# Image 0's expert output, layer norm and token transposes moved into the last slots of the first attention

### What is the reference?

```python
h = tok(x) ; h = concat([cls, h])                       # 1025 tokens x 128
h = h + attn0(layernorm(h))                             # 8 heads of 64, post norm with gamma, beta
h = h + experts(layernorm(h))                           # product-key look-up, below
h = h + attn1(layernorm(h))                             # one head of 128, one row masked
h = h + routed_gqa(layernorm(h))

def experts(x):
    sim = einsum(x @ W_q, keys)                         # two sides, 8 heads, 64 keys
    sx, sy = top_k(sim[0], 16), top_k(sim[1], 16)
    scores, idx = top_k(sx[:, None] + sy[None, :], 16)
    hid = gelu(x . down[idx])                           # exact gelu
    return (softmax(scores) * hid) @ up[idx]

def attn1(x):
    QK = (x @ K[0]) @ (x @ K[1]).T
    c0 = argmin(QK.sum(axis=2)[0])                      # chosen by the batch's first image
    A = softmax(QK / 8) ; A[:, c0, :] = 0
    return A @ (x @ K[2])
```

### Which lines change?

The gelu of image 0 moves into slot 101 of the stream. Image 0's expert weights, their transposes, the expert output, its addition to `h`, the layer norm and the token transposes move into slots 126 to 143, as three new kinds of jobs ("e", "u", "y", three of each, a group each). The statistics use buffers of their own, laid over `xin`. The similarities of tile 12 also become jobs of the stream. After the stream, TensorE starts with the projections of the second attention; VectorE does the look-up of tile 12, then image 1's last post norm with the first row maximum of the second attention and the marking of tile 12 between its steps. The tokens of group 5 are transposed in step 1 of the second attention.

```diff
+TOKENS_STEP = 1
+GELU_SLOT = 101
+OWN_WEIGHTS = 126
+OWN_WEIGHTS_T = (127, 128, 129)
+OWN_EXPERTS = (130, 132, 133)
+OWN_ADDS = (131, 133, 134)
+OWN_RSTD = 135
+OWN_NORM = (140, 141, 142)
+OWN_TOKENS = (141, 142, 143)
...
-        jobs += [(s, 2, "s", 0, 2 * lt + side) for lt in range(LOOKS_IN) for side in range(2)
+        for kind, slots in (("e", OWN_WEIGHTS_T), ("u", OWN_EXPERTS), ("y", OWN_TOKENS)):
+            if s in slots:
+                jobs.append((s, 2, kind, 0, slots.index(s)))
+        jobs += [(s, 2, "s", 0, 2 * lt + side) for lt in range(LOOKS_IN + 1) for side in range(2)
...
 # ScalarE
+                    if kind == "e":
+                        act.wait_ge(own_wexpT_ps, c + 1)
+                        copy(xnT[0:NCAND, CH * c:CH * (c + 1)],
+                             ps[0:NCAND, 7 * BANK:7 * BANK + CH]).then_inc(own_wexpT_sb, 1)
+                        return
...
+                    if kind == "y":
+                        act.wait_ge(xnT_ps[2], c + 1)
+                        copy(xnT[:, CH * c:CH * (c + 1)], ps[:, 7 * BANK:7 * BANK + CH]).then_inc(xnT_ready[2], 1)
...
+                    if s == GELU_SLOT:
+                        gelu(0)
...
-            gelu(0)
-            weights_T(1)
             second_projections()
-            look_tokens(GROUPS - 1)
             look_and_attend()
...
 # VectorE
+            def own_step(s, place):
+                if s == OWN_WEIGHTS and place == 0:
+                    expert_weights(1)
+                elif s in OWN_ADDS and place == 0:
+                    c = OWN_ADDS.index(s)
+                    tiles = h[:, 3 * c:3 * c + 3, :].rearrange("p t d -> p (t d)")
+                    dve.wait_ge(own_eout_ps, c + 1)
+                    nc.vector.tensor_tensor(tiles, ps[0:T, 7 * BANK:7 * BANK + 3 * D], tiles,
+                                            ALU.add).then_inc(own_added, 1)
+                elif s - 1 in OWN_ADDS and place == 1:
+                    c = OWN_ADDS.index(s - 1)
+                    dve.wait_ge(own_added, c + 1)
+                    for t in range(3 * c, 3 * c + 3):
+                        last = nc.vector.bn_stats(own_stats[:, t, :], h[:, t, :])
+                    own_done[0] = counted(last)
+                elif 0 <= 3 * (s - OWN_RSTD) + place - 2 < RSTD_STEPS:
+                    dve.wait_ge(dve_seq, own_done[0])
+                    own_done[0] = counted(own_rstd_step(3 * (s - OWN_RSTD) + place - 2))
+                elif s in OWN_NORM and place == 0:
+                    c = OWN_NORM.index(s)
+                    dve.wait_ge(dve_seq, own_done[0])
+                    for t in range(3 * c, 3 * c + 3):
+                        last = nc.vector.tensor_scalar(y[:, t, :], h[:, t, :], mv_h[:, t, 0:1], rst_h[:, 0, t:t + 1],
+                                                       ALU.subtract, ALU.mult)
+                    last.then_inc(xn_ready[2], 1)
...
+            def last_post_steps():
+                best_of_tile(LOOKS_IN)
+                for k in range(POST_STEPS):
+                    post_step(GROUPS - 1, k)
+                    if k == 8:
+                        attend_max(0)
+                    if 14 <= k < 30 and k % 4 == 2:
+                        mark_best(LOOKS_IN, k // 4 - 3)
...
             stream()
-            expert_weights(1)
-            for k in range(POST_STEPS):
-                post_step(GROUPS - 1, k)
-            dve.wait_ge(eout_ps, 1)
-            link(nc.vector.tensor_tensor(wide(h), banks(3, 3, T, 3 * D), wide(h), ALU.add))
-            rstd_of(h, LN_EPS)
-            normalise(y, h).then_inc(xn_ready[2], 1)
-            nc.vector.tensor_copy(mv_h[:], mv[:])
-            link(nc.vector.tensor_copy(rst_h[:], rst[:, 0:1, :]))
+            last_post_steps()
             look_and_attend()
...
 # TensorE
+                def own_job(kind, c):
+                    tiles = range(3 * c, 3 * c + 3)
+                    first = 7 * BANK
+                    if kind == "e":
+                        pe_.wait_ge(wexp_ready, 1)
+                        for t in tiles:
+                            last = nc.tensor.transpose(ps[0:NCAND, first + T * (t % 3):first + T * (t % 3 + 1)],
+                                                       wexp[:, 0, t, :], ident[0:T, 0:T])
+                        last.then_inc(own_wexpT_ps, 1)
+                    elif kind == "u":
+                        pe_.wait_ge(own_wexpT_sb, c + 1)
+                        for t in tiles:
+                            last = mm(ps[0:T, first + D * (t % 3):first + D * (t % 3 + 1)],
+                                      xnT[0:NCAND, T * t:T * (t + 1)], w_up[:])
+                        last.then_inc(own_eout_ps, 1)
+                    else:
+                        pe_.wait_ge(xn_ready[2], c + 1)
+                        for t in tiles:
+                            last = nc.tensor.transpose(ps[:, first + T * (t % 3):first + T * (t % 3 + 1)],
+                                                       y[:, t, :], ident[0:T, 0:T])
+                        last.then_inc(xnT_ps[2], 1)
...
             def second_projections():
+                pe_.wait_ge(xnT_ready[2], NC)
...
             stream()
-            expert_output(1)
-            normed_T(2, 0)
             second_projections()
```

More of the change, by code:

```diff
@@ L334, in vit_kernel @@
         xinT = ring[0:F, 0, :]
+        spare = xin[:].rearrange("p t f -> p (t f)")
+        own_stats = spare[:, 0:6 * NT].rearrange("p (t n) -> p t n", t=NT)
+        own_rst = spare[:, 6 * NT:10 * NT].rearrange("p (i t) -> p i t", i=4)
         small = sb("small", [128, 64])
@@ L466, in vit_kernel @@
         eout_ps = signal("eout_ps")
+        own_wexpT_ps = signal("own_wexpT_ps")
+        own_wexpT_sb = signal("own_wexpT_sb")
+        own_eout_ps = signal("own_eout_ps")
+        own_added = signal("own_added")
         q1_ps = signal("q1_ps")
@@ L856, in high_part @@
                         return look_hidden(c)
+                    if kind == "e":
[3 more added lines that the diff above has]
+                        return
+                    if kind == "u":
+                        return
+                    if kind == "y":
+                        act.wait_ge(xnT_ps[2], c + 1)
+                        copy(xnT[:, CH * c:CH * (c + 1)], ps[:, 7 * BANK:7 * BANK + CH]).then_inc(xnT_ready[2], 1)
+                        return
                     if kind == "w":
@@ L915, in stream @@
                         look_exp(t)
+                    if s == GELU_SLOT:
+                        gelu(0)
             def second_projections():
-                normed_T(2, xnT, 0)
                 act.wait_ge(q1_ps, 1)
@@ L928, in look_and_attend @@
             def look_and_attend():
-                sims_out(LOOKS)
-                sims_out(LOOKS + 1)
                 left = TILES - LOOKS_IN
@@ L950, in look_and_attend @@
                         sims_out(LOOKS + 2 * s + 3)
+                    if s == TOKENS_STEP:
+                        look_tokens(GROUPS - 1)
                     if s == HIDDEN_STEP:
@@ L1007, in _ @@
             stream()
-            gelu(0)
-            weights_T(1)
             second_projections()
-            look_tokens(GROUPS - 1)
             look_and_attend()
             gelu(1)
-            weights_T(2)
+            weights_T(1)
             act.wait_ge(q1_ps, 4)
@@ L1119, in beside_stream, with own_rstd_step @@
                     nc.vector.tensor_tensor(xn[:], xn[:], over_tiles(bo_t), ALU.add)
+            def own_rstd_step(step):
+                r = rst_h[:, 0, :]
+                a, c, v = (own_rst[:, i, :] for i in range(3))
+                if step == 0:
+                    for t in range(NT):
+                        last = nc.vector.bn_aggr(mv_h[:, t, :], own_stats[:, t, :])
+                    return last
+                if step == 1:
+                    return nc.vector.tensor_scalar_add(v, mv_h[:, :, 1], LN_EPS)
+                if step == 2:
+                    return nc.vector.tensor_scalar(r.bitcast(I32), v.bitcast(I32), -0.5, 1597463007.0,
+                                                   ALU.mult, ALU.add)
+                if step % 3 == 0:
+                    return nc.vector.tensor_tensor(a, r, r, ALU.mult)
+                if step % 3 == 1:
+                    return nc.vector.scalar_tensor_tensor(c, a, -0.5, v, ALU.mult, ALU.mult)
+                return nc.vector.scalar_tensor_tensor(r, c, 1.5, r, ALU.add, ALU.mult)
@@ L1121, in post_step @@
+            own_done = [0]
             def post_step(g, k):
@@ L1189, in stream @@
                         post_step(g, k)
+                    own_step(s, 0)
                     beside_stream(s)
@@ L1206, in stream @@
                         post_step(g, k)
+                    own_step(s, 1)
                     if s < STREAM:
@@ L1219, in stream @@
                         post_step(g, k)
+                    own_step(s, 2)
             def best_of_side(n, half):
@@ L1310, in expert_weights, with attend_max @@
```

(44 more changed lines are left out.)

### Where does the old version spend its time?

One profiled execution on the slowest core, in us unless ns is written; L12 is line 12 of the kernel. 1 busy time (PEld: TensorE's weight loads), 2 busy tenths in 40 slices (PEclk: granted clock), 3 DMA queues, 4 the chain that ended last, 5 costly groups with the idle time before them and its releaser, 6 DMA issues. The chain is left out here.

```text
span 1132.5 us, 17199 instructions; the slowest of 8 cores (1123.4 to 1132.5 us)
## 1 busy us (share of the span) xinstructions
PE 947.8 (84%) x5316; PEld 704.6 (62%) x5316; DVE 824.4 (73%) x3498; ACT 698.2 (62%) x1102; POOL 202.6 (18%) x296
## 2 busy tenths in 40 slices
PE   2589999999989999999889989756567276999986
PEld 2468888877767777777667768533345234555554
DVE  1365556667997889979999999438996579777751
ACT  0288888889877878888888879422223140445453
POOL 0000000003213233323343333202463000000000
PEclk9999999999989999999999999868779577888888
DMA  4332111111122121101111110000000100000000
GB/s 110 80 88 62 39 26 35 28 38 26 41 60 63 39 56 25 27 19 35 30 39 26 26 26 1 1 0 1 1 1 8 21 1 0 1 1 1 1 7 13
DMA packets 40697, 31.23 MB, mean 28 GB/s; under 512 B 16579, under 2 KB 40222, under 8 KB 40606
## 3 DMA queue, kind: packets, MB, share of 16 engines
q1 hardware_dynamic: 39302, 29.02, 11.4%
q10 hardware_dynamic: 1304, 1.11, 0.4%
HBM read 4.36 MB, written 0.52 MB: 4 GB/s over the span
## 5 line engine op out<-in xcount | busy, mean ns | idle before, releaser
L1550 PE MATMUL ps<-pt_whole,v_all 114*128 114x342 f32 x864 | 273.2, 452 | 0.0
L1550 PEld LDWEIGHTS ps<-pt_whole,v_all 114*128 114x128 f32 x864 | 158.6, 190 | 65.0 <-issue 0.5
L1214 DVE CUSTOM_DVE_ANT_0 rings<-rings 114x1025 f32<-114x1025 f32 x144 | 181.2, 1258 | 4.9
L892 ACT ACTIVATE rings<-rings,rowmax 114x1025 f32<-114x1025 f32 x144 | 166.3, 1155 | 28.2 <-DVE rowmax L1214 27.8
L763 ACT ACTIVATE rings<-ps 114x1026 f32<-114x1026 f32 (+1 forms) x146 | 150.0, 1028 | 49.6 <-PE ps L1550 25.3
L763 ACT ACTIVATE pt_whole<-ps 114x1026 f32<-114x1026 f32 x144 | 148.1, 1029 | 45.0 <-PE ps L1768 42.8
L1768 PEld LDWEIGHTS ps<-ident,rings 114*114 114x114 f32 x1296 | 137.5, 135 | 37.2 <-issue 21.9
L1768 PE MATMUL ps<-ident,rings 114*114 114x114 f32 x1296 | 150.7, 262 | 0.3 <-ACT pt_whole L763 0.3
L990 ACT ACTIVATE big<-ps 114x684 f32<-114x684 f32 (+1 forms) x108 | 75.5, 739 | 101.3 <-PE ps L1550 100.2
L1211 DVE TENSOR_SCALAR rings<-rings 114x1025 f32<-114x1025 f32 x144 | 103.0, 715 | 42.3 <-ACT rings L763 27.6
L1480 DVE TENSOR_REDUCE stage<-ps 114x1 f32<-114x342 f32 (+1 forms) x216 | 99.1, 508 | 34.1 <-PE ps L1550 33.9
(11 more groups left out here) (262 smaller groups left out, 1520.7 us busy)
## 6 DMA issues: line engine op xcount, KB each, us to landing
q_high<-pair_high SPq DMA_DIRECT2D x96, 85.5 KB, 2.1
q_rest<-pair_rest SPq DMA_DIRECT2D x96, 85.5 KB, 2.2
k_all<-pair_high SPq DMA_DIRECT2D x48, 85.5 KB, 2.1
k_all<-pair_rest SPq DMA_DIRECT2D x48, 85.5 KB, 2.2
base<-in_position_table SPq DMA_DIRECT2D x1, 513.0 KB
w_vo<-in_L_attn_Wv ACTq DMA_DIRECT2D x1, 512.0 KB
w_o<-in_L_attn_Wo ACTq DMA_DIRECT2D x1, 512.0 KB
routes<-in_L_ffn_W_q SPq DMA_DIRECT2D x2, 256.0 KB
```

What stands on the lines that cost most here:

```text
L892: nc.scalar.activation(mring[:, u % 3, 0:SEQ], mring[:, u % 3, 0:SEQ], ACT.Exp, bias=rowmax[:, u % UNITS:u % UNITS + 1], scale=-1.0, accum ...
L1214: nc.vector.tensor_tensor_reduce(out=mring[:, s % 3, 0:SEQ], in0=ring[:, s % 2, 0:SEQ], in1=mring[:, s % 3, 0:SEQ], scale=-1.0 / math.sqrt ...
L1550: return nc.tensor.matmul(out_, lhsT, rhs, start=start, stop=stop)
```

### How long did it take before?

| | |
|---|---|
| time, median of 3 runs | 1134.16 us (1133.33 to 1135.13) |
| profiled execution, its own time | 1134.31 us |
| its span, slowest core (2) | 1132.5 us; the cores 1123.4 to 1132.5 us |
| PE busy | 947.8 us, 84% |
| DVE busy | 824.4 us, 73% |
| ACT busy | 698.2 us, 62% |
| POOL busy | 202.6 us, 18% |
| mean granted TensorE clock, core 2 | 0.913 of full speed |

### What was predicted before the run?

VectorE was taken to bound the kernel on both sides of the seam; 34.5 us gained (29.5 + 5) less 9.5 paid back (8.5 + 1) gave 25 us less, 1134.2 - 25 = 1109 us, range 1102 to 1119.

### What happened to the run time?

Run time went down by 1.0%.

The changed kernel takes 1122.61 us (median of 4 runs, 1122.02 to 1123.63), the kernel before 1134.16 us beside it (median of 3, 1133.33 to 1135.13). The ratio is 0.9899, 95% interval 0.9879 to 0.9918: 1.0% faster, some 11.5 us, where 25 us were forecast, and outside the forecast range of 1102 to 1119 us. All times in this document are of fast runs; a fourth run of the kernel before, 1209.69 us, was slow, with the cores of one die at a lower granted clock, and is left out like the other slow ones.

The account below looks back on a forecast made before the run.

Parts of the forecast that it names:

- VectorE holds both sides of the seam: Late slots of the first attention and from tile 12's look-up on: VectorE bounds the kernel; in the seam between it mostly waits.
- the first row maximum of the second attention would be out 8 us after the last sum: Seam: projections about 6 us, copies and scores about 3; first scores some 7 us after the last sum, their maximum after 8.
- tile 13 would start 20.5 us after it: Seam: after the first maximum, VectorE has 7.5 us of norm steps and 5.06 us marking tile 12, then tile 13 starts.
- it had started 50 us after it before: Seam before the change: last sum of image 1 at 726.2 us, look-up of tile 13 at 776.1 us.
- 29.5 us were forecast: Seam: tile 13 starts about 20.5 us after the last sum and not 50, so 29.5 us less.
- the look-up of tile 12 fits into VectorE's idle time before the last sum: End of the stream: the look-up proper of tile 12 fits into VectorE's idle time before 726 us.
- 5 us more come at the next tile: Behind tile 13: the marking of tile 12, which stood there before, moves away and adds 5 us, making 34.5 us gained.
- VectorE's new work costs its own time less 0.3 us of slack in 15, 8.5 us: Late stream slots: image 0's work, about 9 us on VectorE, enters slots with 0.3 us free in 15; 8.5 us paid back.
- TensorE's 27 small products: Stream: image 0's products on TensorE run mostly beside VectorE's work; no cost was set down.
- gelu costs 1 us: Slot 101: gelu with two table loads of 1.28 us enters where ScalarE is busy 17.29 of 20 us; about 1 us.
- The strongest way to a slower kernel: Stream: nine jobs share one PSUM bank, each costing a 4.6 us slot; 41 us more, 1142 us; slower was given 0.03.
- 34.5 - 9.5 = 25 us: Whole kernel: 34.5 us gained at the seam less 9.5 us paid back in the stream, 25 us less.

### Why was the prediction right in direction and wrong in size?

The cause of the measured outcome: starting the second attention directly behind the first takes 28 us out of the seam, the path between the last sum of the first attention and the end of the second (146.2 us before, 118.0 after), and 17.5 us of that are paid back ahead of it, since the last slots of the first attention's pipeline, the stream, take 14.6 us longer and the last sum comes another 2.9 us later. The larger part of the pay-back, 9.6 of 17.5 us, came with the nine TensorE jobs for image 0, and not with VectorE's new work: with the jobs and their copies left out, and VectorE's work kept, the kernel took 1114.1 us against 1122.6; with VectorE's work left out and the jobs kept, 1118.05. That the jobs' place and order matter, and not their work alone, is shown twice: moving VectorE's addition, and its other new steps at that place, to the head of their slots gave 4.2 us of the stream back, and moving the token transposes behind the last slot gave 4.0 us, with no work taken away.

The forecast was 1109 us, range 1102 to 1119; 1122.6 us were measured. Step by step:

- That the direction is down, and that VectorE holds both sides of the seam: right. The time fell by 1.0%.
- That the first row maximum of the second attention would be out 8 us after the last sum, and tile 13 would start 20.5 us after it: right, 7.9 and 19.9 us after. That it had started 50 us after it before: misread, since the start of its second side was taken, and the first side began after 47.1 us; the whole look-up is the better measure. The row maximum behind it came 28.7 us earlier, measured from the last sum; 29.5 us were forecast. TensorE waits at most 1.2 us at a time between the last masking and the projections, where it had waited 11.3 us for image 0's norm, so these ran at full clock: the six of q and k in 3.62 us where they took 6.19 before.
- That the look-up of tile 12 fits into VectorE's idle time before the last sum: right, it lies between 734.48 us and the last sum at 744.06 us.
- That 5 us more come at the next tile, because the marking of tile 12 no longer stands there: this step failed. It took VectorE's work for the whole chain behind tile 13; but once the marking was gone from there, VectorE waited 3.4 us for the similarities of tile 14, which the marking had hidden. The row maximum behind tile 14 came 30.2 us earlier, and not 34.5. With the marking alone put back, it came 33.2 us earlier, and the second attention ended 3.4 us earlier than with the change.
- That VectorE's new work costs its own time less 0.3 us of slack in 15, 8.5 us: mis-sized. It costs 3.6 us beside the jobs and 5.4 us without them, though the left-out operations add up to 9.8 us; VectorE's busy time differed by 6.0 us in both pairs of kernels. A full stretch in one window did not mean that every microsecond put there is added to the span.
- That TensorE's 27 small products run "mostly beside it", and so cost nothing: the step that failed most. They are cheap to compute but tie three in-order engines together. The jobs cost 6.7 us in the stream and 2.9 behind it, 9.6 us. TensorE waited 4.44 us for an addition that stood late in VectorE's program, its granted clock fell to 0.84 in these slots, and VectorE waited 2.09 us for what TensorE then did late; doing the addition and VectorE's other new steps at the head of their slots took 4.2 us off the stream, with the clock at 1.00. The token jobs in the last three slots delayed the final exponential; moving them behind the stream took off 1.9 us before and 2.1 us after the last masking. 1.2 us of the first gain lie in slots 141 to 143 too, so by estimate the two explain about 4.9 of the 6.7 us; they were not run together.
- That gelu costs 1 us: slots 100 to 126 grew by 1.5 us, gelu and image 0's weight product together.
- The strongest way to a slower kernel, a slot lost for each of the nine jobs, had the right mechanism with a price of 41 us, over four times what the jobs cost.

In sum: 34.5 - 9.5 = 25 us were forecast; 28.2 - 17.5 = 10.7 us is what the traces have. 6.3 us are missing in the seam: 0.8 at tile 13, 3.5 at tile 14 (the wait in the marking's place), and 2.0 behind it, not followed up. The pay-back is 8.0 us above the forecast: 2.5 (gelu, product, similarities of tile 12) + 5.4 (VectorE's work alone) + 9.6 (the jobs) = 17.5 us, where 1 + 8.5 + 0 had been set down. That VectorE's work was set down 3 us too high hid a part of the miss.

Open: the share of each job but these; how much of the jobs' price is the wait itself and how much TensorE's lower clock behind it; the 1 us that the stream without jobs and VectorE work keeps above gelu and product was not taken apart. Image 0's norm in VectorE's idle time behind slot 143 (6.26 us there) was not tried, and the three changes that each gave time back (VectorE's new steps first, the token transposes later, the marking in its old place) were not run together.

### What carries over to other kernels?

When small jobs are moved into a full pipeline, price them by who must read their result before the next user of the same bank, and where that reader stands in its engine's program: here placing VectorE's same new work at the head of its slot took as much off the stream (4.2 us) as leaving out nearly all of that work did (3.6 us), and gave TensorE its full clock back in the slots of the additions. Moved work has to be cheap where it lands: image 0's work landed in slots where VectorE is 98% busy, and 17.5 of the 28 us won at the hand-over went there. Work that fills a wait (the marking here) looks like part of the chain; before counting it as a gain, ask what the engine will wait for once it is gone.

### What did the runs show of the hardware?

TensorE's clock differed between the two seams by what it had done before. In the windows from 740 to 760 us the granted clock was 0.64 before, where TensorE had waited for norms and copies, 11.29 us at a time, and 0.91 after, where it came straight from the stream. The six 342-column projections (two instructions each) ran at a granted clock of 0.59 before (core 2) and 1.00 after (core 4):

```profile
749.27 6.19 PE L1550 MATMUL ps<-xnT,w_a 128*128 128x342 f32 x12 [1.12 <-ACT xnT L763]
```

```profile
741.80 3.62 PE L1635 MATMUL ps<-xnT,w_a 128*128 128x342 f32 x12
```

The Trainium skill ("TensorE: Matmul & The Clock Gate", Part 1, on the clock gate) says that the default state is throttled and activity releases it, with the two levels 1.2 and 2.4 GHz. By that rule the trace agrees: full level after a busy stretch, mostly half level behind the long waits.

Some operations of VectorE and GpSimd take longer side by side than alone. Timeline after, core 4:

```profile
656.67 3.39 POOL L693 TENSOR_TENSOR stage<-top 114x128 f32<-114x128 f32 x8 [1.12 <-DVE top L1315]
...
657.74 1.23 DVE L1292 CUSTOM_DVE_ANT_0 rings<-rings 114x1025 f32<-114x1025 f32 x1
...
661.98 1.23 DVE L1292 CUSTOM_DVE_ANT_0 rings<-rings 114x1025 f32<-114x1025 f32 x1
...
666.35 0.68 DVE L1289 TENSOR_SCALAR rings<-rings 114x1025 f32<-114x1025 f32 x1
666.36 1.52 POOL L728 TENSOR_TENSOR xn<-xn,stage 114x384 f32<-114x384 f32 x1 [5.10 <-ACT stage L849]
667.06 1.91 DVE L1292 CUSTOM_DVE_ANT_0 rings<-rings 114x1025 f32<-114x1025 f32 x1
...
744.06 1.86 POOL L693 TENSOR_TENSOR stage<-top 114x128 f32<-114x128 f32 x8
```

The masking (line 1292) takes 1.23 us at 661.98 us, with GpSimd idle. At 667.06 us it starts while GpSimd's addition still runs, and takes 1.91 us. That addition had started with VectorE's comparison (line 1289) and takes 1.52 us, where the same takes 0.99 us alone at 743.07 us. At 657.74 us it is the other way round: the masking keeps its 1.23 us, and GpSimd's eight small additions take 3.39 us where they take 1.86 at 744.06 us.

The Trainium skill ("SBUF — State Buffer", SBUF: two separate sides) describes one port pair that VectorE, with two inputs from SBUF, and GpSimd hold exclusively for a whole instruction. The masking has two inputs from SBUF, and the rows agree with it in that one of the two operations is held up, sometimes the one and sometimes the other. The masking's mean rose from 1258 to 1271 ns with the change, some 1.9 us over its 144 calls, though none of its operands changed (both means from the profile pages, core 2 before and core 4 after; the medians of the cores are 1257 and 1267 ns).

The last part of the kernel, from the end of the second attention on, had the same instructions in all these kernels but not one length. It took 255.7 to 255.9 us on six cores and 259.6 and 259.7 us on the slowest two before, and 259.5 to 259.8 us on all eight after, so the gain of the slowest core, which is the metric, is not touched, while the median core gained 8.0 us where the slowest gained 10.7. Without jobs and VectorE work it ranged from 249.9 us on core 5 to 260.8 on core 6. The granted clock goes the same way: from 950 to 1000 us of that execution it was 0.90 on core 5 and 0.77 on core 6, with TensorE busy for 46 of the 50 us on both. Why equal instructions found a different clock is open. Over the whole span (core, span, mean clock):

```profile
core 5: 1095.8 us, clock 0.926
core 6: 1109.9 us, clock 0.900
```
